# Attention cores: maxima turned per quad as bf16 parts, three score buffers, sums inverted through memory, attention handed on transposed

## The chip, the cores and the metric

The kernel runs on one core of a Trainium2 chip. TensorE (PE) multiplies matrices, VectorE (DVE), ScalarE (ACT) and GpSimd (POOL) do elementwise work, SyncE (SP) issues most DMAs, ScalarE some. The metric is the device time of the whole program in microseconds (us), the median of three runs.

## The reference

Eight sequences (B = 8) of N = 512 tokens with D = 256 features go through two decoder layers. Three attentions of H = 16 heads of 16 features stand in it: one causal self-attention and two cross-attentions, the first with a boolean mask. Each is

```python
q, k, v = split_heads(x @ Wq), split_heads(ctx @ Wk), split_heads(ctx @ Wv)   # (B, 16, 512, 16)
scores = einsum('bhqd,bhkd->bhqk', q, k) * scale         # masked entries -inf / -1e15
out = einsum('bhqk,bhkd->bhqd', softmax(scores), v)      # (B, 512, 256) after merging heads
x = x + out @ Wo + bo
```

Between them stand layer norms, a mixture of 8 experts with top-1 routing, a retention layer with a feed-forward part, and at the end a layer with quantised weights and activations.

## The kernel before

The program is a row of phases, each with its own buffers and semaphores: `proj0`, `core0` (causal), `out0`, `proj1`, `core1` (masked), `route`, experts, retention, `proj2`, `core2` (no mask), and `bit` with the last output. All talk through memory: a projection stores q and k as three bf16 parts (`k.split`) and v with a column of ones per head (`k.values`, 32 columns a head, of which column 16 is one).

**A core phase** (`phase_core`) works through 8 batches. A batch is 64 *units* (head h, 128 query rows i) and 16 *steps* (quad q of four heads, 128 keys kt). A unit is one score product (`scores`, L785) into one of two PSUM banks, and one row maximum on VectorE (`maxima`, L986 masked, L989 not). The product of unit u waits until the maximum of unit u - 2 has been taken. A step is two pairs of transposed score products (`scores_t`, L829, with mask products L832 or L834), each pair followed by an `Exp` of 1024 columns on ScalarE (L909), and, one step later, the sum over values (`sum_values`, L816, f32, four heads side by side in 128 partitions). The row maximum enters a transposed product as three extra rows of the stack `qs` (rows 96 to 98, against rows of ones in `ks`).

TensorE runs its instructions in the written order: in each step pair 0, unit, pair 1, unit, the sum of the step before, two units. The units run `ahead` = 52 (causal: 56) before the steps, so the first batch begins with that many units alone and the last batch ends with 13 or 14 steps without units.

The maxima are turned twice a batch, eight heads at a time (`turn`, L795, f32), then split by ScalarE and GpSimd in a chain of five operations (`split_high`, `rests`, `split_middle`) into three bf16 rows, and sent to `qs` by three DMAs on ScalarE's queue (L935) at steps 5 or 6 and 13 or 14, for use from step 8 or 16 on.

A quad's sums (16 features and the sum of the probabilities per head) are copied to `turned` (L917), turned back by TensorE (`turn_quad`, L803, f32), inverted and multiplied on VectorE (L999, L1004) and stored once a batch, 512 KB, in token order.

SyncE loads the stacks of batch n + 2 in two bursts within batch n: after step 7 six DMAs of 128 KB for q and six for k (`load_stacks`, L660), after step 15 the other half of the heads, then the values (1 MB, L671), then the store of attention. With a mask, 512 KB of mask follow. At the start of a phase k's first stacks are issued by ScalarE, all else by SyncE; the first score product waits for half of the heads, and in `core1` the first maximum waits for the mask, which is loaded behind all of q's stacks.

**An output** (`Output`, used in `out0`, `route` and `bit`) loads attention (L1081), turns it on TensorE (L1094), copies it on ScalarE (L1115), multiplies by Wo (L1105) and adds to x (L1123). GpSimd adds the bias to x (L1086). In `route` and `bit` GpSimd's queue also holds the reciprocal root of each batch's layer norm (`norm.power`, L202), which VectorE's normalisation (L208) waits for, and in `route` SyncE's queue holds the loads of four experts, 2 MB each, one every second batch.

Of the kernel before, what the change touches and what calls it, by code (L numbers as in the profile page):

```python
# [5 lines left out]
F32 = mybir.dt.float32  # L6
# [8 lines left out]
P = 128  # L15
# [590 lines left out]

def phase_core(k, tag, scale, causal=False, mask=None):
# [6 lines left out]

    ahead = UNITS // 2 + (24 if causal else 20)
    next_step = (UNITS - ahead) // 4
    turn_step = next_step + 1
    with Phase(k, tag) as ph:
        p_ctx = ph.ctx
        s_bank = [p_ctx.enter_context(nc.psum_tensor(f"{tag}_s{j}", [P, N], F32)) for j in range(2)]  # L620
        t_bank = [p_ctx.enter_context(nc.psum_tensor(f"{tag}_t{j}", [P, 2, N], F32)) for j in range(2)]
        o_bank = p_ctx.enter_context(nc.psum_tensor(f"{tag}_o", [P, N], F32))
        m_bank = p_ctx.enter_context(nc.psum_tensor(f"{tag}_m", [P, N], F32))
# [4 lines left out]
        scratch = ph.two("scratch", [P, N])  # L628
        negmax, negrest = ph.sb("negmax", [H // 2, N]), ph.sb("negrest", [H // 2, N])
        negpart = ph.two("negpart", [H // 2, 3, N], BF16)  # L630
        turned = ph.two("turned", [P, N])
        recip = ph.sb("recip", [P, 4 * TB])
        attn = ph.two("attn", [P, TB, D])
        masked = causal or mask is not None
        neg = NEG_CAUSAL if causal else NEG
        if masked:
            neg_ident = ph.sb("neg_ident", [P, P], BF16)
        if causal:
            ahead_k = ph.sb("ahead_k", [P, P], BF16)
            ahead_q = ph.sb("ahead_q", [P, N])  # L640
# [4 lines left out]
        s_const, s_rows1, s_rows0 = ph.sem("constants"), ph.sem("one_rows_odd"), ph.sem("one_rows_even")  # L645
        s_ld = [ph.pair(f"stacks_loaded_half{h}") for h in range(2)]
        s_v = ph.pair("values_loaded")
        s_s, s_max = ph.pair("scores"), ph.pair("maxima")
        s_mt, s_nm, s_nh, s_nr, s_nmid, s_nlo = (ph.sem(x) for x in ("max_turned", "neg", "neg_high", "neg_rest", "neg_middle", "neg_low"))
        s_mrow = [ph.pair(f"max_rows_half{h}") for h in range(2)]  # L650
        s_t, s_exp = ph.pair("scoresT"), ph.pair("probs")
        s_pv, s_out = ph.pair("probs_used"), ph.sem("quad_out")
        s_ot, s_rc, s_norm = ph.pair("quad_turned"), ph.sem("reciprocals"), ph.sem("normalised")
        s_store = ph.pair("attn_stored")
        LOADS = len(Q_REPS) + len(K_REPS)

        def stack_loads(eng, b, par, half, reps, s, dst):
            for r, part in reps:
                src = k.split[ds(b, 1), s, part, half * P:(half + 1) * P, :].rearrange("b (h e) t -> e (b h) t", e=HD)
                eng.dma_start(dst[par][r * HD:(r + 1) * HD, half * 8:half * 8 + 8, :], src).then_inc(s_ld[half][par], 16)  # L660


        with nc.Block() as block:
            @block.sync
            def _(sp):
                def load_stacks(half, b, par):
                    stack_loads(sp, b, par, half, Q_REPS, 0, qs)
                    stack_loads(sp, b, par, half, K_REPS, 1, ks)
# [8 lines left out]
                def store(b, it, par, nth):  # L677

                    sp.wait_ge(s_norm, (nth * QUADS + QUADS) * 2)
                    sp.dma_start(k.attn[ds(b, 1)].rearrange("b (i p) d -> p (b i) d", p=P), attn[par][:, :, :]).then_inc(s_store[par], 16)  # L680

                for par in ALLX:
                    for half in range(2):
                        if par == 0:

                            stack_loads(sp, 0, 0, half, Q_REPS, 0, qs)
                        else:
                            load_stacks(half, par, par)
                    if mask is not None:
                        load_mask(par, par)  # L690
                    load_values(par, par)
                with sp.Fori(0, B // 2 - 1) as it:
                    for par in ALLX:
                        nth = it * 2 + par
                        if mask is not None:
# [11 lines left out]
                for par in ALLX:  # L707
                    store(B - 2 + par, B // 2 - 1, par, B - 2 + par)
# [1344 lines left out]
```

## Time and profile before

| what | value |
|---|---|
| median of 3 runs | 2889.23 us |
| lowest, highest | 2885.35, 2898.44 us |
| profiled execution, its own time | 2899.46 us |
| its span, first to last instruction | 2897.6 us |
| TensorE busy | 2402.7 us (83%) |
| VectorE busy | 1648.7 us (57%) |
| ScalarE busy | 1292.5 us (45%) |
| mean granted TensorE clock | 0.903 of full |

The three core phases take 181 to 588 us, 753 to 1333 us and 2293 to 2771 us of the span. A page of the profile lists what each engine does in each line; the windows view gives the same for a stretch; the timeline lists instructions in order, with the idle time ahead of each and what ended it.

### The profile page before, as it was taken

Reading aid. Unit: us, or ns where it says so; the run is one execution under the profiler, and the core shown is the slowest. Engines: PE = TensorE matmul, PEld = TensorE weight load, DVE = VectorE, ACT = ScalarE, POOL = GpSimd, SP = SyncE. Lnnn points to the kernel's source line nnn. Section 1 sums busy time; section 2 is a strip of 40 time slices with the busy share of each in tenths; the row PEclk is TensorE's granted clock in tenths of the full one; section 3 lists DMA queues with packets and bytes.
Section 4 is the critical chain, followed back from the end, with each engine's and each line's share of the span. In section 5 each row is a group of like instructions: output and inputs, shape, how many; then the busy total and the mean of one; then the engine's idle time right before and its main releaser. Section 6 shows DMA issues by size and latency. Waiting matters only on the chain. (4 is left out here: it accounts for less than half of the span.)

```text
span 2897.6 us, 42922 instructions
## 1 busy us (share of the span) xinstructions
PE 2402.7 (83%) x12166; PEld 1204.6 (42%) x12215; DVE 1648.7 (57%) x4481; ACT 1292.5 (45%) x1996; POOL 641.2 (22%) x509
## 2 busy tenths in 40 slices
PE   7938989979289999997539999389978589999965
PEld 3413444456123333334516666256655322222233
DVE  5756767535377776752602222346636478878657
ACT  4714655626236665563103333123315437767721
POOL 4530111004411121102230000454433400000022
PEclk9968999989679999998769999699999779999976
DMA  3476766256935455503831110200005865565121
GB/s 126 162 144 84 117 111 93 49 176 227 186 64 86 74 83 80 100 11 108 272 122 33 33 34 32 77 26 0 0 1 187 213 99 79 99 88 84 36 69 64
DMA packets 246465, 269.93 MB, mean 93 GB/s; under 512 B 19104, under 2 KB 217248, under 8 KB 246176
## 3 DMA queue, kind: packets, MB, share of 16 engines
q1 hardware_dynamic: 212576, 227.52, 36.6%
q10 hardware_dynamic: 30656, 32.12, 4.5%
q0 software_dynamic: 3072, 8.39, 0.9%
q8 instruction: 70, 1.15, 0.2%
q14 instruction: 91, 0.75, 0.1%
HBM read 168.35 MB, written 98.44 MB: 92 GB/s over the span
## 5 line engine op out<-in xcount | busy, mean ns | idle before, releaser
L909 ACT ACTIVATE core_probs<-core_t 128x1024 f32<-128x1024 f32 (+3 forms) x768 | 680.6, 912 | 427.4 <-PE core_t L832 184.9
L785 PE MATMUL core_s<-core_ks,core_qs 96*128 96x512 bf16 (+3 forms) x1536 | 530.1, 382 | 183.3 <-DMA core_ks<-qk_split 88.0
L829 PE MATMUL core_t<-core_qs,core_ks 99*128 99x512 bf16 (+3 forms) x1536 | 479.3, 359 | 13.8 <-ACT core_probs L909 7.4
L986 DVE CUSTOM_DVE_ANT_0 core_scratch<-core_s,core_add_q 128x512 f32<-128x512 f32 x512 | 342.4, 689 | 168.7 <-PE core_s L785 135.1
L785 PEld LDWEIGHTS core_s<-core_ks,core_qs 96*128 96x128 bf16 x1536 | 128.0, 98 | 673.5 <-DVE core_rowmax L989 225.9
L989 DVE TENSOR_REDUCE core_rowmax<-core_s 128x1 f32<-128x512 f32 x512 | 335.2, 687 | 84.8 <-PE core_s L785 77.9
L816 PE MATMUL core_o<-core_probs,core_vs 128*32 128x512 f32 (+3 forms) x3072 | 370.8, 555 | 0.7 <-ACT core_probs L909 0.7
L986 DVE CUSTOM_DVE_ANT_0 core_scratch<-core_s,core_ahead_q 128x128 f32<-128x128 f32 (+3 forms) x512 | 234.9, 488 | 115.3 <-PE core_s L785 106.7
L747 POOL TENSOR_TENSOR core_negrest<-core_negmax,core_negpart 8x512 f32<-8x512 f32 x48 | 55.2, 1149 | 1046.8 <-ACT core_negpart L926 1046.8
L829 PEld LDWEIGHTS core_t<-core_qs,core_ks 99*128 99x128 bf16 x1536 | 149.8, 99 | 146.3 <-ACT core_probs L909 40.4
L832 PE MATMUL core_t<-core_one_k,core_neg_ident 128*128 128x512 bf16 x464 | 178.6, 385 | 0.0
L1571 DVE COPY moe_hid<-moe_bank 128x512 f32<-128x512 f32 x78 | 53.9, 691 | 174.3 <-PE moe_bank L1494 174.3
L311 POOL TENSOR_TENSOR proj_parts<-proj_rest,proj_parts 128x512 bf16<-128x512 f32 x96 | 123.0, 1311 | 109.0 <-ACT proj_parts L462 109.0
L1550 ACT ACTIVATE moe_hidT<-moe_bank,moe_b 128x128 f32<-128x128 f32 x312 | 84.9, 383 | 139.0 <-PE moe_bank L1513 139.0
L1494 PE MATMUL moe_bank<-expert_w,moe_xT 128*128 x312 | 142.7, 601 | 1.5 <-issue 0.9
L1503 PE MATMUL moe_bank<-expert_w,moe_hidT 128*128 x624 | 141.2, 379 | 0.4 <-ACT moe_hidT L1550 0.4
L1503 PEld LDWEIGHTS moe_bank<-expert_w,moe_hidT 128*128 128x128 f32 x624 | 115.6, 190 | 15.2 <-issue 1.1
L924 ACT ACTIVATE core_negmax<-core_m 8x512 f32<-8x512 f32 x48 | 28.2, 587 | 198.8 <-PE core_m L795 198.8
L547 DVE TENSOR_TENSOR proj_rest<-proj_qk,proj_parts 128x512 f32<-128x512 f32 x96 | 80.5, 855 | 63.2 <-ACT proj_parts L457 59.2
L1698 PE MATMUL ret_bank<-ret_w,ret_g 128*128 128x256 f32 x512 | 115.4, 384 | 0.8 <-ACT ret_g L1746 0.8
L1689 PE MATMUL ret_bank<-ret_hT,ret_w 128*128 128x512 f32 x256 | 112.0, 593 | 1.2 <-ACT ret_g L1746 1.2
L816 PEld LDWEIGHTS core_o<-core_probs,core_vs 128*32 128x32 f32 x3072 | 60.8, 108 | 114.6 <-ACT core_probs L909 53.9
(233 smaller groups left out, 3368.2 us busy)
## 6 DMA issues: line engine op xcount, KB each, us to landing
qk_split<-proj_parts SPq DMA_DIRECT2D x96, 384.0 KB, 2.7
core_qs<-qk_split SPq DMA_DIRECT2D x288, 128.0 KB, 4.8
core_ks<-qk_split SPq DMA_DIRECT2D x252, 128.0 KB, 7.5
v_heads<-proj_v SPq DMA_DIRECT2D x24, 1024.0 KB, 5.0
core_vs<-v_heads SPq DMA_DIRECT2D x24, 1024.0 KB, 10.8
attn_out<-core_attn SPq DMA_DIRECT2D x24, 512.0 KB, 3.3
proj_cx<-in_ctx ACTq DMA_DIRECT2D x16, 512.0 KB, 4.4
expert_w<-in_moe_w SPq DMA_DIRECT2D x8, 1024.0 KB, 7.7
```

Source lines behind the costliest of these rows:

```text
L311: nc.gpsimd.tensor_tensor(parts[par][:, s, m, 2, :], rest[j][:, :], parts[par][:, s, m, 1, :], ALU.subtract).then_inc(s_lo[par], 1)
L785: nc.tensor.matmul(s_bank[u % 2][:, 0:n], qs[par][0:SROWS, h, i * P:(i + 1) * P], ks[par][0:SROWS, h, 0:n], start=True, stop=True).then_in ...
L816: last = nc.tensor.matmul(o_bank[j * VW:(j + 1) * VW, c0:N], vs[par][:, kt, (4 * q + j) * VW:(4 * q + j + 1) * VW], probs[s % 2][:, j, c0: ...
L829: last = nc.tensor.matmul(out, ks[par][0:MROWS, h, kt * P:(kt + 1) * P], qs[par][0:MROWS, h, c0:N], start=True, stop=not masked)
L832: last = nc.tensor.matmul(out, neg_ident[:, :], one_k[par][:, kt, :], start=False, stop=True)
L909: nc.scalar.activation(probs[s % 2][:, 2 * pair:2 * pair + 2, c0:N], t_bank[pair][:, :, c0:N], ACT.Exp, scale=scale).then_inc(s_exp[pair], 1)
L986: nc.vector.tensor_tensor_reduce(out=scratch[u % 2][:, 0:n], in0=s_bank[u % 2][:, 0:n], in1=add, scale=1.0, scalar=-3.0e38, op0=ALU.add, o ...
L989: nc.vector.reduce_max(out, s_bank[u % 2][:, 0:n], AX.X).then_inc(s_max[u % 2], 1)
L1494: last = nc.tensor.matmul(ps[1 + half][:, :], xT[par][:, c, :], k.w1[:, ds(e, 1), c, half * 512:half * 512 + 512], start=(c == 0), stop=(c ...
L1503: last = nc.tensor.matmul(ps[5 + par][:, 0:D], hidT[:, c, :], k.w2[:, ds(e, 1), c, :], start=(c == 0), stop=(c == FC - 1))
L1689: last = nc.tensor.matmul(ps[4 + f % 2][:, :], w1[:, c, f * P:(f + 1) * P], hT[:, c, :], start=(c == 0), stop=(c == KC - 1))
L1698: last = nc.tensor.matmul(ps[6 + i // 2][:, (i % 2) * D:(i % 2 + 1) * D], g[:, f, i * P:(i + 1) * P], w2[:, f, :], start=(f == 0), stop=(f ...
```

## The change

In a core phase:

- Three score banks (`RING_BANKS`) are used in turn. The units and the turns of maxima share the ring: 64 + 4 turns make 68 slots of a period of `BATCH_SLOTS` = 69. A slot waits for the user three slots earlier, a maximum on VectorE or a copy on ScalarE. `m_bank` is gone.
- The units run 28 ahead of the steps in all three cores. In a step the order is pair 0, two units, pair 1, one unit, the sum, one unit.
- Maxima are turned per quad. GpSimd splits 128 x 16 maxima into three bf16 parts by four dependent operations, TensorE turns them by four bf16 products with 12 columns of weights at the end of steps 1, 5, 9 and 13, ScalarE copies the 12 rows at the start of the next step and sends all with one DMA behind that step's first Exp. The step that needs them is 4, 8, 12 or 16. The sign sits in `ks`, whose extra rows are -1.
- `turn_quad`, `invert` per quad and `normalise` are gone from the core. Each quad's 128 x 512 sums (256 KB) are stored as they are, by SyncE. Later SyncE loads the 16 rows of sums of the batch as 128 x 64, VectorE inverts them once, SyncE stores them to `k.recips`.
- At the start of a phase stacks are loaded per quad (64 KB a DMA), masks ahead of the second quad, and the first unit waits for the first quad only.

In an output, attention is loaded transposed from the stored sums, the inverse sums are loaded with each row repeated over 16 partitions, GpSimd multiplies the two (128 x 1024), and the turning on TensorE and the copies on ScalarE are gone. The multiply stands ahead of the bias and of the next `norm.power` in GpSimd's queue. The inverse sums of the last batch are made at the start of the output.

The core of the diff:

```diff
-                    pe.wait_ge(s_max[u % 2], nth * (UNITS // 2) + u // 2)
-                    nc.tensor.matmul(s_bank[u % 2][:, 0:n], qs[par][0:SROWS, h, i * P:(i + 1) * P], ks[par][0:SROWS, h, 0:n],
+                    wait_slot(slot_of(u), nth, first)
+                    nc.tensor.matmul(s_bank[slot_of(u) % RING_BANKS][:, 0:n], qs[par][0:SROWS, h, i * P:(i + 1) * P], ks[par][0:SROWS, h, 0:n],
...
+                def parts(q, nth, par, first=False):
...
+                    nc.gpsimd.tensor_copy(pt[:, :, 0:4], rm).then_inc(s_part, 1)
+                    nc.gpsimd.tensor_tensor(maxrest[:, :, :], rm, pt[:, :, 0:4], ALU.subtract).then_inc(s_part, 1)
+                    nc.gpsimd.tensor_copy(pt[:, :, 4:8], maxrest[:, :, :]).then_inc(s_part, 1)
+                    nc.gpsimd.tensor_tensor(pt[:, :, 8:12], maxrest[:, :, :], pt[:, :, 4:8], ALU.subtract).then_inc(s_part, 1)
...
+                def turn(q, nth, first=False, last=False):
+                    slot = turn_slot(q)
+                    pe.wait_ge(s_part, (nth * QUADS + q) * 4 + 4)
...
+                        last = nc.tensor.matmul(s_bank[slot % RING_BANKS][0:12, i * P:(i + 1) * P], maxpart[q % 2][:, i, :], ident16[:, :],
...
+                        if s % TB == 0:
+                            q = s // TB
+                            pe.wait_ge(s_mrow[q % 2], nth * 32 + q // 2 * 16 + 16)
...
+                def send_max(q, nth, par):
+                    act.wait_ge(s_mc, nth * QUADS + q + 1)
+                    act.dma_start(qs[par][SROWS:MROWS, 4 * q:4 * q + 4, :], maxrow[q % 2][:, :]).then_inc(s_mrow[q % 2], 16)
...
+                def batch(it, par, nth, first=False, left=2):          # SyncE
+                    if not first:
+                        store(3, nth - 1)
+                    if mask is not None and left == 2:
+                        load_mask(nth + 2, par)
+                    store(0, nth)
+                    if not first:
+                        load_sums(nth - 1)
+                    if left == 2:
+                        sp.wait_ge(s_t[1], nth * STEPS + STEPS // 2)
+                        load_half(0, nth + 2, par)
+                    store(1, nth)
+                    if not first:
+                        keep_recips(nth - 1)
+                    store(2, nth)
+                    if left == 2:
+                        sp.wait_ge(s_t[1], nth * STEPS + STEPS)
+                        load_half(1, nth + 2, par)
+                        load_values(nth + 2, par)
...
+    def normalise(self, pool, it, par):                                # Output
+        pool.wait_ge(self.s_at[par], it * 16 * KC + 16 * KC)
+        pool.wait_ge(self.s_over[par], it * 16 * KC + 16 * KC)
+        self.nc.gpsimd.tensor_tensor(self.atT[par][:, :, :], self.atT[par][:, :, :], self.over[par][:, :, :], ALU.mult).then_inc(self.s_atT[par], 1)
...
                     if left == 2:
+                        attn_out.normalise(pool, it + 1, par)
                         attn_out.add_bias(pool, b + 2, par)
```

## Rows read from the trace of the kernel before

**Rows 1.** Windows: stretch, us, busy per engine (instructions), clock, DMA share, GB/s; timeline.

```profile
181.10:198.30 17.20, 0.04 (x1) 0.04 (x2) 6.88 (x1) 0.00 (x0) 8.57 (x7) 0.50 1.09 119
198.30:235.40 37.10, 21.75 (x61) 6.22 (x62) 24.91 (x111) 3.13 (x4) 2.29 (x2) 0.50 1.14 172
235.40:252.00 16.60, 15.37 (x101) 6.80 (x101) 9.43 (x41) 8.49 (x12) 1.15 (x1) 0.79 0.01 2
789.90:830.20 40.30, 30.74 (x54) 5.66 (x55) 33.35 (x101) 1.84 (x3) 11.31 (x5) 0.50 0.77 117
...
789.91 0.69 DVE L986 CUSTOM_DVE_ANT_0 core_scratch<-core_s,core_add_q 128x512 f32<-128x512 f32 x1 [27.74 <-POOL core_add_q L741]
```

**Rows 2.** Windows of one steady batch, causal core and unmasked core.

```profile
296.00:340.00 44.00, 41.33 (x347) 19.37 (x348) 31.95 (x144) 26.29 (x44) 4.59 (x4) 1.00 0.73 124
2447.00:2499.00 52.00, 49.52 (x284) 15.05 (x280) 43.52 (x77) 37.13 (x43) 4.58 (x4) 1.00 0.59 93
```

**Rows 3.** Timeline: copies of a quad's sums, one batch apart, each core.

```profile
295.79 0.57 ACT L917 ACTIVATE core_turned<-core_o 128x512 f32<-128x512 f32 x1
339.50 0.57 ACT L917 ACTIVATE core_turned<-core_o 128x512 f32<-128x512 f32 x1
1108.31 0.60 ACT L917 ACTIVATE core_turned<-core_o 128x512 f32<-128x512 f32 x1 [0.30 <-PE core_o L816]
1170.68 0.60 ACT L917 ACTIVATE core_turned<-core_o 128x512 f32<-128x512 f32 x1 [0.30 <-PE core_o L816]
2473.87 0.60 ACT L917 ACTIVATE core_turned<-core_o 128x512 f32<-128x512 f32 x1 [0.30 <-PE core_o L816]
2526.09 0.60 ACT L917 ACTIVATE core_turned<-core_o 128x512 f32<-128x512 f32 x1 [0.30 <-PE core_o L816]
```

**Rows 4.** Timeline of one step of the unmasked core, TensorE, then VectorE.

```profile
2470.84 0.60 PE L829 MATMUL core_t<-core_qs,core_ks 99*128 99x512 bf16 x2
2471.68 0.39 PE L785 MATMUL core_s<-core_ks,core_qs 96*128 96x512 bf16 x1 [0.25 <-DVE core_rowmax L989]
2472.65 1.07 PE L816 MATMUL core_o<-core_probs,core_vs 128*32 128x512 f32 x8
...
2470.93 2.63 DVE L989 TENSOR_REDUCE core_rowmax<-core_s 128x1 f32<-128x512 f32 x4 [0.38 <-PE core_s L785]
2474.19 0.69 DVE L989 TENSOR_REDUCE core_rowmax<-core_s 128x1 f32<-128x512 f32 x1 [0.63 <-PE core_s L785]
```

**Rows 5.** Timeline: sending the first maxima rows, and the product that waits.

```profile
225.01 1.24 ACTq L935 DMA_DIRECT2D core_qs<-core_negpart  x1
...
235.38 0.59 PE L829 MATMUL core_t<-core_qs,core_ks 99*128 99x512 bf16 x1 [0.23 <-DMA core_qs<-core_negpart]
```

**Rows 6.** DMA queues in 225-233, 233-236, 254-257: packets, MB, share.

```profile
q1 hardware_dynamic: 1275, 1.34, 114.4%
...
q10 hardware_dynamic: 48, 0.02, 3.2%
...
q10 hardware_dynamic: 32, 0.02, 2.6%
```

**Rows 7.** Windows of the two load bursts of a causal-core batch.

```profile
280.00:298.00 18.00, 16.86 (x142) 7.70 (x141) 12.91 (x59) 11.32 (x18) 2.19 (x2) 1.00 1.06 175
302.00:315.00 13.00, 12.26 (x104) 5.82 (x105) 9.93 (x46) 6.57 (x11) 0.00 (x0) 1.00 0.96 123
```

**Rows 8.** Windows: first output phase, output part of the routing phase.

```profile
589.00:632.00 43.00, 36.86 (x192) 32.59 (x192) 12.48 (x34) 8.90 (x16) 0.32 (x1) 0.90 0.70 226
1352.00:1416.00 64.00, 55.33 (x320) 48.31 (x319) 43.26 (x125) 13.69 (x26) 24.84 (x32) 0.89 0.67 216
```

**Rows 9.** GpSimd's multiply, grouped; VectorE's normalisation beside GpSimd, and alone.

```profile
L1658 POOL TENSOR_TENSOR ret_z<-ret_z,ret_ln1s 128x1024 f32<-128x1024 f32 x8 | 18.8, 2353 | 16.7 <-DVE ret_z L208 16.7
...
2815.81 2.85 DVE L208 TENSOR_SCALAR bit_xn<-x_res,bit_ln_mean_var,bit_ln_rstd 128x256 f32 x4 [1.06 <-POOL bit_ln_rstd L202]
...
2881.13 1.38 DVE L208 TENSOR_SCALAR bit_xn<-x_res,bit_ln_mean_var,bit_ln_rstd 128x256 f32<-128x256 f32 x4 [0.90 <-POOL bit_ln_rstd L202]
```

More of the change, by code:

```diff
@@ new lines, in _ @@
+                if mask is not None:
+                    load_mask(1, 1)
+                load_half(0, 1, 1)
+                load_half(1, 1, 1)
+                load_values(1, 1)
+                batch(0, 0, 0, first=True)
+                batch(0, 1, 1)
+                with sp.Fori(1, B // 2 - 1) as it:
+                    for par in ALLX:
+                        batch(it, par, it * 2 + par)
+                batch(B // 2 - 1, 0, B - 2, left=1)
+                batch(B // 2 - 1, 1, B - 1, left=0)
@@ L766, in units_of @@
+                if mask is not None:
+                    add_mask(0, 1)
+                    one_mask(0, 1)
+                batch(0, 0, 0, first=True)
+                batch(0, 1, 1)
+                with pool.Fori(1, B // 2 - 1) as it:
+                    for par in ALLX:
+                        batch(it, par, it * 2 + par)
+                batch(B // 2 - 1, 0, B - 2, left=1)
+                batch(B // 2 - 1, 1, B - 1, left=0)
             def units_of(s, nth, par, last):
-                first = ahead + 4 * s
+                first = AHEAD + 4 * s
@@ L875, in batch @@
-                        if s == turn_step:
-                            turn(1, nth, par, s_norm if not first else None, nth * QUADS * 2)
-                        if s == turn_step + STEPS // 2 and not last:
-                            turn(0, nth + 1, npar, s_norm, (nth * QUADS + 2) * 2)
-                for u in range(ahead):
-                    if u % (UNITS // 2) == 0:
-                        wait_loaded(u // (UNITS // 2), 0, 0)
-                    if u == 0 and masked:
-                        pe.wait_ge(s_const, 6 if causal else 2)
-                    scores(u, 0, 0)
-                    if u == UNITS // 2:
-                        turn(0, 0, 0, None, 0)
+                        for v in units[3:4]:
+                            scores(*v, first=first and v[2] == par)
@@ new lines, in batch, with start @@
+                        if s % TB == 1:
+                            q = (s // TB + 1) % QUADS
+                            if q:
+                                turn(q, nth, first, last)
+                            elif not last:
+                                turn(0, nth + 1)
+                def start():
+                    pe.wait_ge(s_const, CONSTS)
+                    for u in range(AHEAD):
+                        if u % QUNITS == 0:
+                            pe.wait_ge(s_ld0[u // QUNITS], 16 * LOADS)
+                        scores(u, 0, 0, True)
+                        if u == turn_unit(0):
+                            turn(0, 0, True)
@@ L1137, in _ @@
             def _(sp):
+                out.load(sp, 0, 0, 0)
                 out.load_weights(sp)
-                for it, par, b in batches(sp):
-                    out.load(sp, b, it, par)
+                out.load_sums(sp)
+                out.load(sp, 1, 0, 1)
+                out.keep_sums(sp)
+                with sp.Fori(1, B // 2) as it:
+                    for par in ALLX:
+                        out.load(sp, it * 2 + par, it, par)
             @block.gpsimd
@@ L1152, in _ @@
             def _(pe):
-                out.turn(pe, 0, 0)
                 pe.wait_ge(out.s_w, out.w_all)
-                for it, par, b, first, left in pipelined(pe):
-                    if left:
-                        out.turn(pe, *after(it, par))
+                for it, par, b in batches(pe):
                     out.products(pe, it, par)
@@ L1323, in _ @@
             def _(act):
-                for par in ALLX:
-                    attn_out.copies(act, 0, par)
-                for it, par, b, first, left in pipelined(act):
+                for it, par, b in batches(act):
                     act.wait_ge(s_t[par], it + 1)
```

472 lines of the change are left out of this document (230 added, 242 removed).

## Prediction

> **What bounds the kernel now.** I read the windows by stage first, then the timeline of single steps, then the DMA view. The program is serial by phases, so each is priced by itself. Three things stand out.
>
> Heads of the core phases. In the causal core the first score product comes 17.2 us after the loads are issued, and then 56 units run alone for 37.1 us before the first step [rows 1]: 0.66 us a unit, VectorE's pace with two banks. The masked core has 52 units in 40.3 us (0.78 each), and its first maximum had waited 27.7 us for GpSimd's mask, which waited for memory [rows 1]. The unmasked core repeats that pattern without the mask wait. All of it runs at the lower clock level (0.50 granted, 1.2 GHz).
>
> Steady batches. The quad copies one batch apart give 43.7, 62.4 and 52.2 us a batch for the causal, masked and unmasked core [rows 3], or 2.73, 3.90 and 3.26 us a step. In the unmasked core nobody is full: TensorE stops for a bank (0.25 us) and VectorE idles 0.38 to 0.63 us between its groups of four maxima [rows 4]. That is the ping-pong of two banks. In the causal core VectorE is busy 32 of 44 us and ScalarE 26 [rows 2].
>
> Transfers. They come in two bursts a batch, 18 and 13 us long at a DMA share near 1 [rows 7], with quiet between, and what ScalarE sends in the quiet is seen moving within 3 us of its issue (at 254.4, in the third line of [rows 6]).
>
> **Heads.** A quarter of the stacks (0.75 MB) at the 119 GB/s of the first window takes 6.3 us, with 2 us around it 8.5: 8.7 us sooner. 28 units fewer at 0.66 save 18.6 us (24 at 0.78: 18.7 in the other two). In the masked core the mask now follows 0.75 MB instead of all of q, so that the first maximum comes some 20 us sooner rather than 8.7 us.
>
> Against it stands the send of the maxima. Before, the first rows were issued at 225.01 and the product that needed them ran at 235.38 [rows 5]. In 225 to 233 SyncE's queue q1 moved 1275 packets and ScalarE's q10 has no line at all; q10's 48 packets appear in 233 to 236, when q1 was nearly empty [rows 6]. So a small transfer issued behind a backlog of loads waits for most of it. The Trainium skill ("DMA: Bandwidth & Descriptors", section "Queues, rings and completion order") says the opposite of what I build on: each DMA engine goes round-robin between its queue rows, packet by packet, so that a small DMA on ScalarE's row would overtake. By that rule the rows of 225.01 would have landed some 8 us earlier; this trace disagrees for this case, and the sum goes by the rows. The rule's outcome is the first rival.
>
> After the change the first row is sent about 16 us after the first unit, amid the same 8 MB of loads. I take 5.5 us of wait for it and 6 us for the second quad's in the causal core, 7 in all in the masked, 9.5 in the unmasked (bounds 0 and 10 us each, the 10 of [rows 5]). Heads: 27.3 - 11.5 = 16, 38.7 - 7 = 32, 27.4 - 9.5 = 18. **Sum -66 us**, bounds -94 and -35.
>
> **A step with three banks.** A 512-column product follows the last by 0.22 us (two take 0.60 where one takes 0.38), the value sum takes 1.0 [rows 4]. The unmasked step is 8 x 0.22 + 1.0 = 2.76 us of TensorE against 2.63 of VectorE. In the new order each unit finds its bank's maximum finished: the third back ended at least 0.2 us before. I take 2.78. Masked: four products more, 3.64, with the turns 3.68. Causal: the unions of VectorE and ScalarE give floors of 2.0 and 1.7 us (32 and 26 over 16), the old value 2.73 is the ceiling; products vary between 128 and 512 columns, so waits remain: I take 2.3. The f32 turns of quads go, four bf16 turns of 12 columns a batch come.
>
> GpSimd's four dependent operations on 128 x 16 have about 1.7 us between the last maximum they need and the end of the step that turns them. Nothing in the rows has that shape; between 0 and 1 us of wait for each of 96 turns. I take 12 us in all, since a turn that comes before a wait for rows costs nothing.
>
> **The wait that comes in.** Step 4q waits for the maxima rows of quad q, sent at the start of step 4q - 2 plus a copy and an Exp, about 2 us. The bursts begin 0.43 step before steps 0 and 8, so that quads 1 and 3 are sent 2.43 steps plus 2 us into a burst and needed 4.43 steps in: 10.2, 16.3 and 12.3 us (causal, masked, unmasked). All loads of the burst have been issued by then. Before, the sends stood at steps 5 or 6 and 13 or 14, in the quiet. The burst at step 8 lasts 13.0 us [rows 7] plus 0.9 for a 256 KB store now in it; the one at step 16 lasts 18.0 with the old 512 KB store (1.7), so 17.2, and 2 more with the mask. In [rows 5, 6] the rows arrived a little before q1 was empty; I take 1.5 to 2 us before the end: ready at 12.0, 15.9 and (masked) 17.9. Waits per batch: causal 1.8 + 5.7, masked 1.6, unmasked 3.6. While TensorE waits, everything behind it in its queue waits: units, hence VectorE's maxima, hence the next turn; and ScalarE has nothing to exponentiate. After a pause of that size the granted clock can fall; the four steps after the head took 16.6 us at a mean of 0.79 [rows 1], against 10.9 at full clock. I add 1.5 us a batch in the causal and 1 in the unmasked core.
>
> Batch: causal 36.8 + 7.5 + 1.5 = 45.8 (+2.1), masked 58.9 + 1.6 + 0.5 = 61.0 (-1.3), unmasked 44.5 + 3.6 + 1.0, rounded up to 49.3 (-2.9). Five batches (1 to 5) see both bursts: -10.5. Batch 0 from step 4 on, batch 6, and batch 7, which now has nine steps with units instead of two or three, give together about 0, +1 and -8. With the 12 us for turns **steady -5 us**.
>
> **Outputs.** In `out0` a batch took 43/8 = 5.4 us with its start, at 226 GB/s [rows 8]; it now moves 1.67 MB instead of 1.15. One buffer's round is load 6, multiply 2.35 (a 128 x 1024 GpSimd operation, [rows 9]), product 3.5 = 11.8 us for two batches. Against some 4.3 between batches now: 8 x 1.6 = 13, and 1 for a longer start. In `bit` and `route` GpSimd's multiply stands ahead of the reciprocal root that VectorE waits for. In `bit` it fits into GpSimd's idle time, but VectorE's normalisation took 2.85 us beside GpSimd's bias adds and 1.38 alone [rows 9]; 2.35 us more of GpSimd's work costs VectorE about half of it, 1.2 a batch: 10. (The skill's page "SBUF — State Buffer" has the shared port as an exclusive lock, the loser fully blocked; then the price is up to 2.35 x 8 = 19. The rows' ratio of two lies between.) In `route`, 64 us for the eight batches [rows 8], each second load of attention stands behind 2 MB of expert weights, some 8 us; the multiply waits for it and the root behind it waits too: three times 6, and 2 for the traffic: 20, bounds 8 and 40. The cores end 1.5 us sooner each, without the last inversion. **Outputs 14 + 10 + 20 - 4 = +40 us.**
>
> **Sum.** -66 - 5 + 40 = -31 us. The profiled execution took 2899.5 us and goes to 2868; it lies 10 us above the median of the runs, 2889.2, so the median goes to **2858 us**.
>
> **Rivals.**
>
> *Small transfers overtake* (the page's rule). No wait at steps 4 and 12 and none in the heads: the waits and clock losses of about 54 + 10 + 28 us and the 28 of the heads go, **2738 us**. For it: q10 and q1 shared the engines evenly while stacks were loaded from both. Against: [rows 5, 6]. 0.13.
>
> *The wait for rows decides, and the kernel is slower.* Place: step 4 and step 12. The rows land only when the burst is empty (17.2 or 19.2, and 13.9 us), and each pause of over 3 us leaves TensorE some microseconds at the lower level. Waits 7.0 + 3.7, 3.0, 4.9 + 1.6, and clock 4, 2 and 2 us a batch: over the forecast 5.8, 3.4 and 4.0 for each of six batches, 79 us: **2937 us**. It decides from the point where the steps are so short that 4.43 of them end before the burst, which is so in the causal core at any step under 3 us. For it: the clock falls to 0.50 wherever TensorE idles [rows 1]. Against: pauses here are shorter. 0.22.
>
> *The ring brings nothing*: step times stay, since a turn's slot, held by ScalarE's copy, or the wait for GpSimd's parts gives the gain back. Then the burst waits are 3.8, 0 and 1.5 us, and the batches cost +4.8, 0 and +1.5 instead of +2.1, -1.3 and -2.9: 44 us above the forecast, **2902 us**. 0.13.
>
> **Chances.** The forecast has 0.52 and, alone, reaches from 2825 to 2890. A measurement of this kernel tells 0.5% (14 us) from no change. Faster than 2874.8: 0.41 of the forecast and the first rival, 0.54. Within: 0.18. Slower than 2903.7: 0.28. Range: 2755 to 2940 leaves out some 0.08 below and 0.10 above.
>
> **What would show it.** Right: the first score about 9 us after the loads' issue and the first step near 215 instead of 235.4; steps of 2.8 us in the unmasked core away from bursts; L829 idle for the DMA of the maxima rows, some 6 us before step 4 of each causal batch, 1 to 3 before step 12; causal batches longer than 43.7 us, unmasked shorter than 52.2; the root in `route` late behind the multiply every second batch. Wrong: no idle time of L829 for that DMA (first rival), or causal batches near 50 us with the clock at 0.50 in each (second), or DVE and PE idle in turn as now (third).

## The result and the profile after

The changed kernel takes 2931.97 us (2927.13 to 2950.13), the kernel before 2889.07; the ratio is 1.0155 (95% interval 1.0106 to 1.0204). Forecast were 2858 us and a gain, measured was a loss of 43 us. The second rival had 2937 us.

The program is serial by phases, so the difference of the two profiled executions (2929.3 against 2897.6 us of span, +31.7) splits into phases. A phase runs here from its first load to that of the next; routing ends at the choice of experts (`route_top`). The phases that the table leaves out differ by -3 us together.

| phase | before | after | measured | forecast |
|---|---|---|---|---|
| `core0`, causal | 407.9 | 429.5 | +21.6 | |
| `core1`, masked | 580.5 | 537.6 | -42.9 | |
| `core2`, no mask | 478.3 | 462.4 | -15.9 | |
| the three cores | | | -37.2 | -75 |
| of it, to the first quad's copy | 245.4 | 166.5 | -78.9 | -66 |
| of it, from there to the last copy | 1204.8 | 1253.4 | +48.6 | -5 |
| of it, from there to the next phase | 16.6 | 9.7 | -7.0 | -4 |
| `out0` | 42.5 | 80.8 | +38.3 | +14 |
| `route`, to the choice | 91.2 | 111.9 | +20.7 | +20 |
| `bit` with the output | 125.4 | 138.5 | +13.1 | +10 |

The heads gained more than forecast, routing and the last phase lost what was forecast. Two places hold the miss: the steady batches, 54 us, and the first output phase, 24 us. Of the +48.6 us from the first copy to the last, the causal core has +44.0, the masked -4.0 and the unmasked +8.5. The windows of the kernel after (stretch, us, then busy time by PE, PEld, DVE, ACT, POOL, clock, DMA share, GB/s) show where to look: the head of `core0`, a causal batch, a stretch of it inside a burst, the one behind the burst, `out0`, and the load stretch within it.

```profile
178.80:208.60 29.80, 10.65 (x33) 3.12 (x34) 15.83 (x57) 1.87 (x2) 13.14 (x13) 0.50 1.11 173
296.00:347.00 51.00, 41.71 (x337) 19.31 (x336) 30.92 (x129) 25.74 (x40) 3.34 (x16) 0.90 0.64 106
365.00:375.00 10.00, 9.56 (x93) 4.42 (x85) 7.73 (x33) 6.32 (x10) 0.83 (x4) 1.00 1.11 150
375.00:390.00 15.00, 10.49 (x69) 4.55 (x66) 6.23 (x26) 5.84 (x8) 0.83 (x4) 0.77 0.41 116
608.30:689.00 80.70, 39.95 (x128) 31.81 (x128) 12.59 (x33) 0.00 (x0) 19.06 (x9) 0.73 0.49 173
654.50:658.50 4.00, 0.00 (x0) 0.00 (x0) 0.27 (x1) 0.00 (x0) 0.00 (x0) 1.00 0.53 186
```

The head is 30 us to the first step (54.3 before: 17.2 and 37.1 in [rows 1]). A causal batch has a clock of 0.90 where [rows 2] had 1.00. The third line is the surprise in the good sense: at a DMA share above 1 TensorE is 96% busy at full clock, so traffic alone does not slow the steps. The fourth is what comes behind it: a pause, and a clock of 0.77. In the last line the output's loads keep the transfer engines busy for half of the time (0.53).

The timeline of the kernel after, a quad copy one batch apart for each core (as [rows 3]), and then the sends of maxima rows for steps 4 and 12 in the causal core with the products that wait:

```profile
292.85 0.60 ACT L1024 ACTIVATE core_turned<-core_o 128x512 f32<-128x512 f32 x1
344.10 0.60 ACT L1024 ACTIVATE core_turned<-core_o 128x512 f32<-128x512 f32 x1
1123.68 0.60 ACT L1024 ACTIVATE core_turned<-core_o 128x512 f32<-128x512 f32 x1 [0.22 <-PE core_o L922]
1184.85 0.60 ACT L1024 ACTIVATE core_turned<-core_o 128x512 f32<-128x512 f32 x1 [0.22 <-PE core_o L922]
2493.09 0.60 ACT L1024 ACTIVATE core_turned<-core_o 128x512 f32<-128x512 f32 x1 [0.65 <-PE core_o L922]
2546.72 0.60 ACT L1024 ACTIVATE core_turned<-core_o 128x512 f32<-128x512 f32 x1 [1.29 <-PE core_o L922]
...
268.87 0.73 ACTq L1036 DMA_DIRECT2D core_qs<-core_maxrow  x1
277.85 0.61 PE L935 MATMUL core_t<-core_qs,core_ks 99*128 99x512 bf16 x1 [4.94 <-DMA core_qs<-core_maxrow]
...
296.68 0.73 ACTq L1036 DMA_DIRECT2D core_qs<-core_maxrow  x1
303.03 0.39 PE L935 MATMUL core_t<-core_qs,core_ks 99*128 99x512 bf16 x1 [2.31 <-DMA core_qs<-core_maxrow]
```

Batches of 51.3, 61.2 and 53.6 us stand against 43.7, 62.4 and 52.2. The two waits are 4.9 and 2.3 us, forecast were 5.7 and 1.8. The DMA queues while the first of them lasts (packets, MB, share), in 270-276 and in 276-277.5, answer to [rows 6]: ScalarE's q10 has no line until the burst is nearly through; in the records its rows start 7.5 us after their issue, 2.4 us before the burst's last packet.

```profile
q1 hardware_dynamic: 820, 1.02, 112.9%
...
q1 hardware_dynamic: 271, 0.54, 103.2%
q10 hardware_dynamic: 15, 0.01, 2.6%
```

### The profile page after: what moved, and what is told of

Same layout as the page of the kernel before. It is cut to its first block and busy times, and to the rows that moved or that the text cites. A ratio compares the mean times of both kernels' runs of the same rounds, so it can differ in the third digit from the quotient of the medians.

```text
span 2929.3 us, 43298 instructions
## 1 busy us (share of the span) xinstructions
PE 2347.5 (80%) x11782; PEld 1172.7 (40%) x11831; DVE 1600.8 (55%) x4217; ACT 1246.8 (43%) x1900; POOL 677.9 (23%) x827
## 5 line engine op out<-in xcount | busy, mean ns | idle before, releaser
L896 PE MATMUL core_s<-core_ks,core_qs 96*128 96x512 bf16 (+3 forms) x1536 | 523.9, 379 | 111.9 <-DMA core_ks<-qk_split 63.7
L935 PE MATMUL core_t<-core_qs,core_ks 99*128 99x512 bf16 (+3 forms) x1536 | 500.7, 371 | 100.0 <-DMA core_qs<-core_maxrow 95.9
L1082 DVE TENSOR_REDUCE core_rowmax<-core_s 128x1 f32<-128x512 f32 x512 | 326.5, 686 | 109.9 <-PE core_s L896 105.2
L922 PE MATMUL core_o<-core_probs,core_vs 128*32 128x512 f32 (+3 forms) x3072 | 377.1, 564 | 1.0 <-ACT core_probs L1016 0.9
L896 PEld LDWEIGHTS core_s<-core_ks,core_qs 96*128 96x128 bf16 x1536 | 150.2, 100 | 548.1 <-DVE core_rowmax L1079 235.2
L816 POOL CAST core_maxpart<-core_rowmax 128x16 bf16<-128x16 f32 x96 | 18.8, 196 | 1157.7 <-issue 466.2
L1031 ACT ACTIVATE core_maxrow<-core_s 12x512 bf16<-12x512 f32 x96 | 56.4, 587 | 176.0 <-PE core_s L908 175.9
L1569 PEld LDWEIGHTS moe_bank<-expert_w,moe_hidT 128*128 128x128 f32 x624 | 115.6, 190 | 15.4 <-issue 1.1
```

What stands on the lines that cost most here:

```text
L896: nc.tensor.matmul(s_bank[slot_of(u) % RING_BANKS][:, 0:n], qs[par][0:SROWS, h, i * P:(i + 1) * P], ks[par][0:SROWS, h, 0:n], start=True, ...
L922: last = nc.tensor.matmul(o_bank[j * VW:(j + 1) * VW, c0:N], vs[par][:, kt, (4 * q + j) * VW:(4 * q + j + 1) * VW], probs[s % 2][:, j, c0: ...
L935: last = nc.tensor.matmul(out, ks[par][0:MROWS, h, kt * P:(kt + 1) * P], qs[par][0:MROWS, h, c0:N], start=True, stop=not masked)
L1082: nc.vector.reduce_max(out, bank[:, 0:n], AX.X).then_inc(s_max, 1)
L1569: last = nc.tensor.matmul(ps[5 + par][:, 0:D], hidT[:, c, :], k.w2[:, ds(e, 1), c, :], start=(c == 0), stop=(c == FC - 1))
```

## Experiments

Ratios are to the kernel before, measured beside each run, with their 95% interval. The kernel before took 2889 to 2893 us beside them, so a few us between the totals of two runs say nothing, and small effects are read from phases.

**1. Loads in four pieces, each behind a send.** The two bursts a batch become four, one quad's stacks each, issued when the Exp behind which the rows are sent has ended. Quads 1 and 2 follow at + 11 and + 15 in the same way, quad 3 and the values of batch nth + 1 at + 3.

```diff
-                        sp.wait_ge(s_t[1], nth * STEPS + STEPS // 2)
-                        load_half(0, nth + 2, par)
+                        sp.wait_ge(s_exp[0], nth * STEPS + 7)
+                        load_quad(0, nth + 2, par)
...
```

> The changed kernel with its steady loads cut into four pieces a batch, a quad's stacks each (0.75 MB, 6 to 7 us), every piece issued only when the maxima rows of steps 2, 6, 10 or 14 are sent, instead of two bursts of 13 and 17 us. Theory (the rows wait behind a burst, and the pause drops the clock): in the changed kernel a causal batch takes 51.2 us, of which 39.2 are four quiet quads of 9.8, 7.5 the two waits for rows and 4.5 the lower clock after them; the last two go, so 40 to 42 us; unmasked batches go from 54 to 48, masked ones stay at 61.2. Over seven and more batches a core that is 70 + 40 us: about 2825 us. Rival (memory traffic itself slows the steps, or the quiet quads are quick only because others are slow): batches stay within 2 us of 51 and 54, 2905 to 2935 us.

Measured: 2804.59 us (2802.0 to 2813.18), ratio 0.9703 (0.9678 to 0.9727), 127 us less than the changed kernel; in the profile 114 of them are in the batches and 12 in the heads, where the edit cuts batch 1's loads too. Causal batches 39.8, unmasked 47.5, masked 61.2 us; no product waits for rows in a steady batch, but for one 0.17 us. Windows of the run, a causal and an unmasked batch:

```profile
260.00:300.00 40.00, 37.80 (x342) 18.04 (x342) 30.78 (x132) 25.49 (x41) 3.35 (x16) 1.00 0.45 136
2380.00:2428.00 48.00, 47.76 (x279) 14.16 (x278) 41.66 (x67) 36.30 (x42) 3.35 (x16) 1.00 0.37 114
```

The same bytes a batch, in less time, at a clock of 1.00. The rival (traffic slows the steps) falls. The edit does two things at once, rows ahead of the loads and pieces shorter than the gap; which of them is needed was not tried. And TensorE is busy 37.8 of 40 and 47.8 of 48 us: it is now the floor of both.

**2. What the pause costs beyond its length.** Idle products fill TensorE's time ahead of the two waits, in the causal core.

```diff
+                            if causal and q in (1, 3):
+                                pe.wait_ge(s_exp[0], nth * STEPS + s)
+                                for j in range(24 if q == 1 else 11):
+                                    nc.tensor.matmul(t_bank[0][:, j % 2, :], ks[par][0:SROWS, 4 * q - 4, 0:P], qs[par][0:SROWS, 4 * q - 4, :],
+                                                     start=True, stop=True)
                             pe.wait_ge(s_mrow[q % 2], nth * 32 + q // 2 * 16 + 16)
```

> The changed kernel with 24 and 11 idle score products (5.3 and 2.4 us at the full clock) ahead of TensorE's waits for rows at steps 4 and 12, in the causal core alone. Theory (of the 12 us that a causal batch has over its quiet quads some 4.5 are the clock, which falls when TensorE pauses): the granted clock stays at 1.00, the waits are filled but not shortened, and a causal batch goes from 51.2 to about 47 us: 30 us less in all, 2902 us. Rival (the pause costs only its own length, the rest is traffic or VectorE): batches stay at 51 us and the time within 6 us of 2932.

Measured: 2930.59 us (2925.18 to 2940.13), ratio 1.0143 (1.0119 to 1.0167). The batches went from 51.2 us to between 47.2 and 47.8, as the theory had it, but the time did not move: I had forgotten that batches 6 and 7, which have no burst behind some or all of these waits, pay for the fills in full. So once more without them there:

> As the first run with idle products ahead of the waits for rows in the causal core, but none where no burst stands behind the wait (step 12 of batch 6, both steps of batch 7). There the fills cost 15 us in batches that have no wait, which hid what they gave. Theory (a pause of TensorE costs its length and about 4 us of lower clock a batch): batches of 47.4 us again and no loss at the end, core0 about 18 us shorter than in the changed kernel: 2914 us. Rival: within 5 us of 2932.

Measured: 2929.73 us (2918.67 to 2936.84), ratio 1.0118 (1.0097 to 1.014). Batches of 47.2 to 48.1 us, and `core0` 415.6 us instead of 429.5: 14 us, where 18 were expected. In the time of the whole program that does not show: the intervals of the two kernels overlap, and other phases differ by 3 us either way between executions. One batch of this run:

```profile
297.00:344.00 47.00, 44.28 (x365) 20.24 (x363) 29.86 (x126) 24.15 (x39) 3.35 (x16) 1.00 0.70 115
```

The clock is 1.00 where the changed kernel has 0.90, and the batch is 3.7 us shorter, although the fills (5.3 and 2.5 us in the trace) last 0.6 us longer than the waits that they cover. So the clock's share of a batch is 3.7 us or a little more, read from the phase and its batches, not from the total.

**3. Another queue for the rows.** In the causal core GpSimd's software queue sends them instead of ScalarE's.

```diff
-                                send_max(turned_quad, nth, par)
+                        wait_apart(ph, pool, s_mc, nth * QUADS + q + 1)
+                        pool.dma_start(qs[par][SROWS:MROWS, 4 * q:4 * q + 4, :], maxrow[q % 2][:, :]).then_inc(s_mrow[q % 2], 16)
```

> The changed kernel, but in the causal core the maxima rows are sent from GpSimd's software queue instead of ScalarE's. Theory A (the backlog stands in what SyncE's and ScalarE's hardware queues share, and a third kind of queue passes it): rows land within 4 us of their issue, the waits at steps 4 and 12 and their clock loss go, causal batches of 41 us, 2865 us. Theory B (the transfer engines work in order of arrival whatever the queue): the rows still move only when the burst is nearly over, batches stay at 50 to 52 us, 2925 to 2945 us.

Measured: 2949.85 us (2943.45 to 2954.74), ratio 1.0204 (1.0182 to 1.0226): theory B. The send and the product that waits:

```profile
272.89 0.57 POOL L827 DMA_DIRECT2D core_qs<-core_maxrow  x1 [2.01 <-DVE core_rowmax L1090]
...
280.62 0.61 PE L945 MATMUL core_t<-core_qs,core_ks 99*128 99x512 bf16 x1 [4.34 <-DMA core_qs<-core_maxrow]
```

In the records the transfer's packets start 6.3 us after that issue, 2.0 us before the burst's last packet, and 1.15 us after an issue that finds the engines quiet. A third kind of queue does not pass the backlog. What counts, for this load at least, is what has been issued before: in experiment 1 rows sent first moved after 1.4 us although 0.75 MB followed at once, and those of every fourth send, which found a load under way, after 2.4 to 2.8. Where in the path the rows stand was not seen.

**4. Two score buffers instead of three**, all else as changed (`RING_BANKS = 2`, `BATCH_SLOTS = 68`).

> The changed kernel with two score buffers in turn instead of three (68 slots a batch instead of 69), all else as it is. Theory (the third bank is what shortened the quiet steps): quiet quads go back from 11.8 to 13 us unmasked, 15.3 to 15.7 masked, 9.8 to 10.7 causal; part of it is taken from the waits for rows; batches 55 to 57, 63 and 52 to 53: 30 to 50 us slower, 2970 us. Rival (the shorter step comes from the order of pairs and units or from the maxima turned in bf16): within 8 us of 2932.

Measured: 3007.05 us (2998.01 to 3020.68), ratio 1.0408 (1.0369 to 1.0448), 75 us more, where 30 to 50 were expected; quiet unmasked quads took 13.7 us instead of 11.8, masked ones 15.4 instead of 15.3, causal ones 11.5 to 12.1 instead of 9.8. TensorE's stops are back (0.25 us each, as in [rows 4]):

```profile
2440.77 0.60 PE L935 MATMUL core_t<-core_qs,core_ks 99*128 99x512 bf16 x2
2441.61 0.39 PE L896 MATMUL core_s<-core_ks,core_qs 96*128 96x512 bf16 x1 [0.25 <-DVE core_rowmax L1082]
2443.47 2.63 DVE L1082 TENSOR_REDUCE core_rowmax<-core_s 128x1 f32<-128x512 f32 x4 [0.63 <-PE core_s L896]
2444.22 0.39 PE L896 MATMUL core_s<-core_ks,core_qs 96*128 96x512 bf16 x1 [0.25 <-DVE core_rowmax L1082]
```

The rival "the ring brings nothing" falls: the third bank is what the new order of pairs and units stands on.

**5. The output's loads over all engines.** Partitions are ordered (head, eighth feature) instead of (head of a half, feature), Wo's rows likewise; then the inverse sums, now the same for both halves, are loaded once.

```diff
-            eng.dma_start(self.atT[par][:, c, :], self.k.attn[ds(b, 1), QUADS // KC * c:QUADS // KC * (c + 1)]
-                          .rearrange("b q (j w) t -> b q j w t", w=VW)[:, :, :, 0:HD, :].rearrange("b q j w t -> (b q j) w t"))
+            eng.dma_start(self.atT[par][:, c, :], self.k.attn[ds(b, 1)]
+                          .rearrange("b q (j w) t -> b q j w t", w=VW)[:, :, :, HD // KC * c:HD // KC * (c + 1), :].rearrange("b q j w t -> (b q j) w t"))
```

> The changed kernel with the rows of attention and of the inverse sums ordered by head and eighth of a feature (16 x 8 instead of 8 x 16 per load), Wo's rows to match: the same bytes, but the outermost size of each load is 16. Theory (the new loads keep only 8 of the 16 transfer engines busy: a share of 0.5 at 200 GB/s in the trace, where the loads of before ran at 380): a buffer's 1 MB takes 2.6 us instead of 5.1, a round of two batches in the first output 14.6 instead of 17.1, that phase 70 us instead of 81, and some 5 us each in the other two outputs: 2912 us. Rival (issue and landing latency and the pauses of TensorE make the round, the rate does not matter): within 5 us of 2932.

Measured: 2927.93 us (2925.41 to 2933.55), ratio 1.0135 (1.0117 to 1.0153); `out0` 74.2 us, `route` 105.1, `bit` 135.9, together 16 us less. The total shows 4 of them; `core2` was 2.5 us and `core0` 2 us longer in the profile. The second run:

> As the run before it, and the inverse sums, which are now the same for both halves of the features, are loaded once (256 KB instead of 512 KB a batch) and read twice by GpSimd's multiply. Theory (rate and bytes of the load set the round): 0.6 us less a load, 3 to 6 us less than the run before it: 2907 us. Rival (issue and landing latency): no difference to it over 3 us. If GpSimd's multiply gets slower with the repeated operand, its mean of 2.35 us will show it.

Measured: 2919.22 us (2916.14 to 2924.91), ratio 1.0101 (1.0081 to 1.0121); `out0` 67.5, `route` 101.3, `bit` 136.6, the multiply still 2.35 us: 26 us less in the three phases than in the changed kernel, 13 of them in the total. The load stretch of a round, kernel after first and then the first of these runs:

```profile
671.50:675.50 4.00, 0.00 (x0) 0.00 (x0) 0.42 (x2) 0.00 (x0) 0.00 (x0) 1.00 0.53 202
```

```profile
658.00:660.50 2.50, 1.26 (x6) 0.76 (x4) 1.21 (x4) 0.00 (x0) 0.00 (x0) 1.00 1.03 290
```

The DMA share goes from 0.53 to 1.03. In the records 8 to 10 packets are under way at a time in the first, 14 to 18 in the second. The Trainium skill ("DMA: Bandwidth & Descriptors", section "Why a DMA increments its semaphore by 16 and not by 1") has this as a rule: a transfer uses the largest number of engines up to 16 that divides the outermost size on both sides. The change's loads have 8 heads outermost, the mended ones 16; by that rule 8 and 16 engines, and this trace agrees.

**6. The reciprocal root ahead of the multiply** in GpSimd's queue, in routing and the last phase.

```diff
+                    if left:
+                        nit, npar = after(it, par)
+                        norm.power(pool, npar, nit)
                     if left == 2:
                         attn_out.normalise(pool, it + 1, par)
                         attn_out.add_bias(pool, b + 2, par)
-                    if left:
-                        nit, npar = after(it, par)
-                        norm.power(pool, npar, nit)
```

> The changed kernel with the reciprocal root ahead of the multiply and the bias in GpSimd's queue, in the routing phase and in the last one. Theory (the prediction's term: the root stands behind a multiply that waits for a load behind 2 MB of expert weights): of the 20.7 us that routing lost, three times 5.4 go, in the last phase about 2: 2914 us. Rival (the load itself sets the pace, so that the product is late instead of the root): VectorE's wait for the root turns into one for the product, within 6 us of 2932.

Measured: 2950.58 us (2946.67 to 2960.94), ratio 1.0216 (1.0189 to 1.0242); routing 114.7 us instead of 111.9. First the kernel after: the root is ready to run at 1412.2 and runs at 1417.99, behind the multiply and four bias adds; and VectorE's groups in the routing phase (busy and mean, then idle time).

```profile
1412.03 0.17 DVE L198 TENSOR_SCALAR route_ln_var_eps<-route_ln_mean_var 128x4 f32<-128x4 f32 x1
1412.97 2.34 POOL L1163 TENSOR_TENSOR route_atT<-route_atT,route_over 128x1024 f32<-128x1024 f32 x1 [10.90 <-DMA route_over<-attn_recips]
1415.27 2.76 POOL L1168 TENSOR_TENSOR x_res<-x_res,route_bias_out 128x256 f32 x4
1417.99 1.02 POOL L202 TENSOR_TENSOR route_ln_rstd<-route_ln_var_eps,minus_half 128x4 f32<-128x4 f32 x1
...
L208 DVE TENSOR_SCALAR route_xn<-x_res,route_ln_mean_var,route_ln_rstd 128x256 f32<-128x256 f32 (+1 forms) x32 | 16.4, 576 | 31.0 <-POOL route_ln_rstd L202 31.0
L1188 DVE TENSOR_TENSOR x_res<-x_res,route_bank 128x256 f32<-128x256 f32 (+1 forms) x32 | 11.6, 415 | 14.1 <-PE route_bank L1178 14.1
```

And the same of the run:

```profile
1394.32 1.02 POOL L202 TENSOR_TENSOR route_ln_rstd<-route_ln_var_eps,minus_half 128x4 f32<-128x4 f32 x1 [6.87 <-DVE route_ln_var_eps L198]
1395.31 2.34 POOL L1163 TENSOR_TENSOR route_atT<-route_atT,route_over 128x1024 f32<-128x1024 f32 x1
1395.48 4.51 DVE L208 TENSOR_SCALAR route_xn<-x_res,route_ln_mean_var,route_ln_rstd 128x256 f32<-128x256 f32 x4 [1.24 <-POOL route_ln_rstd L202]
1397.61 2.96 POOL L1168 TENSOR_TENSOR x_res<-x_res,route_bias_out 128x256 f32<-128x256 f32 x4
...
L208 DVE TENSOR_SCALAR route_xn<-x_res,route_ln_mean_var,route_ln_rstd 128x256 f32<-128x256 f32 (+1 forms) x32 | 30.3, 1006 | 9.5 <-POOL route_ln_rstd L202 9.5
L1188 DVE TENSOR_TENSOR x_res<-x_res,route_bank 128x256 f32<-128x256 f32 (+1 forms) x32 | 11.9, 416 | 25.3 <-PE route_bank L1178 25.3
```

The stall that the prediction named is real, and mending it gains nothing. The wait for the root falls by 21.5 us; the normalisation itself grows by 13.9, since it now starts just behind the multiply and takes 4.51 us instead of 1.38, and the wait for the product grows by 11.2. In the records the first of the four takes 2.32 us, as long as the multiply beside it, and the other three 0.81 each, beside bias adds of 0.77; alone one takes 0.41. The whole time rose by 19 us, of which the outputs explain 4; 10 of the rest are in `core2` (472 against 462 us), which the edit does not touch; its batches with waits for rows vary by some us between executions.

**7. Expert weights behind routing.** On the mended kernel (experiment 8) SyncE's four loads of 2 MB are issued after the last batch of the phase.

> As the run before it, and SyncE's four expert loads (2 MB each) moved behind the last batch of the routing phase. Theory (attention's loads stand behind 2 MB of expert weights every second batch): the phase goes from 101 to about 88 us up to the choice of experts, and up to 15 us are given back in the scatter, whose rows now stand behind 8 MB more. Rival (GpSimd's multiply and VectorE's share of the port set the pace): 98 to 101 us, and the whole program slower by the scatter's wait.

Measured: 2784.6 us (2782.34 to 2787.1), ratio 0.962 (0.9603 to 0.9637). Routing takes 86.6 us instead of 103.7: the 2 MB ahead of every second load of attention are worth 17 us. The following phases take 21.4 us more. GpSimd's first scatter shows where:

```profile
1381.46 1.23 POOL L1364 DMA_INDIRECT slots_in<-route_over,place  x1 [51.78 <-DMA route_over<-xn_rows]
```

It waits for rows that stand behind 8 MB of weights; without the edit (experiment 8) the same scatter waited 30.8 us, for VectorE. The whole time is the same as without the edit, 2784.6 against 2784.3 us. A stall moved, not removed, as expected.

**8. All of it.** Experiments 1, 5 and 6 together, then 1 and 5 without 6.

> The changed kernel with all that the theories name mended: steady loads in four pieces a batch behind the sends, output loads with 16 as the outermost size and the inverse sums loaded once, and the root ahead of the multiply. If the parts add up: 2805 - 25 - 18 = 2762 us, 4.4% under the kernel before. If the outputs overlap in what they gain (load and root hide each other): 2785 us. Batches of 39.8, 61.2 and 47.5 us as in the run with the pieces alone.

> The changed kernel with the steady loads in four pieces and the output loads over 16 engines with the inverse sums loaded once, GpSimd's order left as the change has it. In the run with the other order the routing phase took 111 us up to its choice of experts, without it 101: 2789 - 10 = 2779 us if VectorE's normalisation, which ran beside GpSimd's multiply there, was what cost it. If the order was neutral: 2789 us.

Measured: 2789.44 us (2782.05 to 2793.72), ratio 0.9654 (0.9637 to 0.9671), and 2784.33 us (2766.18 to 2787.51), ratio 0.9597 (0.9571 to 0.9622); two of the six executions of the second took 2766 and 2771 us. Routing took 110.9 us in the first and 103.7 in the second. The version without the new order is 109 us faster than the kernel before and 148 faster than the changed one. The parts add up to less than expected (2762): the output loads give 20 us instead of 25, the order costs instead of giving 18.

## Why the prediction was wrong, by its steps

*What bounds the kernel.* "In the causal core VectorE is busy 32 of 44 us and ScalarE 26" left out the first number of the same row: TensorE 41.3 of 44 [rows 2]. The causal core was TensorE's, and stayed so.

*Heads, -66.* Measured -20.0, -36.8 and -22.1 us to the first quad's copy: -79. The first score product came 8.6 us after the loads' issue, as forecast. The waits for rows were longer than taken: 7.4 and 6.5 us in `core0` against 11.5 together, 8.4 in `core1` against 7, 7.7 and 3.5 in `core2` against 9.5. What more than made up for it is a gain that the sum left out: the 28 units that still run alone take 0.49 us each in the causal and 0.61 in the unmasked core, 0.66 and 0.77 before. So -79 for -66 is two misses that partly cancel.

*A step with three banks.* Unmasked 2.78 forecast, 2.84 measured in a step without a turn; masked 3.68, and 15.3 / 4 = 3.83; causal 2.3, and 9.8 / 4 = 2.45. The floors of 2.0 and 1.7 were those of the other two engines; experiment 1 shows TensorE 95% busy at 2.5 us a step. The step that holds a turn is 0.4 us longer in the unmasked core, on TensorE itself, where 0.125 a turn had been put. **The step's price is the first term that failed.** For a batch it is 2.4 us too low in the causal, 2.3 in the masked and 2.7 in the unmasked core, of which the 0.5 set aside for four turns covers little.

*The wait that comes in.* The mechanism and its place were right to the step. Causal 7.3 us measured in the batch shown and 6.0 to 7.5 in the others, 7.5 forecast; unmasked 3.5 + 1.2 in the batch from 2488 on, 3.6 forecast; masked one wait of 1.0 in the whole core where 1.6 a batch were forecast, for the steps there were longer than thought. **The second term that failed is the clock behind the wait.** "I add 1.5 us a batch in the causal and 1 in the unmasked core": experiment 2 has 3.7 or a little more in the causal. The first point returns here: TensorE is the engine that is full, so nothing covers its slower products. The causal batch by its parts: 39.7 without waits, 7.3 of waits, 3.7 of clock make 50.7 of the 51.2 measured; forecast were 36.8, 7.5 and 1.5. In the unmasked core nobody filled the waits: 47.5 without waits and 4.7 of waits leave 1.4 of a batch of 53.6 us, which is the clock at most.

*Outputs, +40.* `route` 20.7 for 20 and `bit` 13.1 for 10. The sum for `route` was right, its reason only half: the load behind the weights costs the time (17 us, experiment 7), but the root behind the multiply was only where it showed (experiment 6). In `bit` and `route` the price of GpSimd beside VectorE was taken as half of the multiply; experiment 6 shows 1.38 become 4.51 us, and the first of the four as long as the whole multiply. The rule of the Trainium skill that the prediction had set against the rows ("SBUF — State Buffer", section "SBUF: two separate sides": an exclusive lock, and the loser waits it out) agrees with that row. `bit` paid 13 us, between the 10 taken and the 19 of that rule; how much of it is this overlap was not tried. **`out0`, +14 forecast and +38 measured, is the third term that failed.** "Load 6, multiply 2.35, product 3.5 = 11.8 us for two batches" is 8.6, 2.5 and 6.1 = 17.1 us in the trace: between the issue at 650.61, the multiply at 659.20, the product at 661.67 and the next issue at 667.75:

```profile
650.61 1.46 SPq L1152 DMA_DIRECT2D out_atT<-attn_sums  x2
...
659.20 2.34 POOL L1163 TENSOR_TENSOR out_atT<-out_atT,out_over 128x1024 f32<-128x1024 f32 x1 [9.69 <-DMA out_over<-attn_recips]
661.67 6.54 PE L1178 MATMUL out_bank<-out_wo,out_atT 128*128 128x256 f32 x19 [7.81 <-POOL out_atT L1163]
```

The load keeps half of the transfer engines busy (experiment 5; mending that gave 6.6 us of the phase, and 13 with the inverse sums loaded once), and the product, behind a pause of 7.8 us, has a granted clock of 0.50 in its first 3 us; what this clock costs was not tried apart. Four rounds of 5.3 us more make 21 of the missing 24 us; the start, with the first product 14.4 us into the phase instead of 7.9, is the rest and a little more.

*The rivals.* The first, small transfers that overtake, is refuted for this load: the eight sends of the causal core between 215 and 400 us that fell into a burst moved 4.0 to 9.0 us after their issue, those between them after 1.4, and experiment 3 rules out the choice of queue. (It was the rule of the Trainium skill, "DMA: Bandwidth & Descriptors", section "Queues, rings and completion order"; these runs disagree with it.) The third falls with experiment 4. The second gave the right sum, 2937, for half of the right reason, which is luck: its clock loss (4 us causal) was right, its longer waits (10.7 us) were not, and it left the outputs and the step's price as they were. (Its masked excess is 2.9 us by its own terms, 3.0 + 2 against 1.6 + 0.5, and not 3.4: 2934.)

*The chances.* 0.28 for the side that came, with 0.22 for the rival that named the place. The forecast's own numbers had the causal core at 45.8 against 43.7, the wrong way round for a gain; what carried the sum were the unmasked core and the heads. That was reason enough to give the second rival more.

## What to carry to other kernels

Issue the small transfers that an engine waits for ahead of the loads, not behind them: cutting the loads into pieces shorter than the gap and issuing each behind the small one turned a 1.5% loss into a 3% gain here. Name the full engine of every stage before pricing a step or a pause: here a pause of the full engine cost its length and the clock after it. And look at the outermost size of a new load: here 8 instead of 16 halved the transfer engines' busy share at equal bytes.

## What the runs showed of the hardware

The clock's price: two pauses of 4.9 and 2.3 us a batch brought the granted clock from 1.00 to 0.90 over the batch, and with TensorE kept busy in the same waits it stayed at 1.00. Rows sent from ScalarE's and from GpSimd's queue both started only when a burst of SyncE's loads was nearly through (7.5 and 6.3 us after issue, 2.4 and 2.0 before the burst's last packet; 1.4 and 1.15 after issue in the quiet). Loads with 8 as the outermost size ran at a DMA share of 0.53 and 202 GB/s, with 16 at 1.03 and 290. Four normalisations on VectorE took 4.51 us beside GpSimd's multiply and bias adds and 1.38 alone.
